# Second mixture of experts: weighted results accumulated into the output by indirect DMA

## The diff under test

The router's probabilities are stored beside each token's row (`l_rows` has 256 + 16 columns), so a gathered row brings its own weight for its expert. VectorE takes that column into `wslot` and multiplies each result by it on the way out of PSUM. The residual is stored to `out` before the experts' results exist, and GpSimd sends each result with an accumulating indirect DMA straight into `out`. Empty rows go to rows behind the output that are cut off. Rows of one DMA are always different tokens, so a shared tail goes out as two DMAs, each with the other half pointed at unused rows, and the scatters of an expert wait until those of the expert before have landed. There are six `y2` buffers instead of three, and the shared tail comes first of an odd expert's three results, not last. `y_choices`, its zeroing, the load of both choices and the last pass over the tiles are gone.

```diff
-            down_units += [(e, [(slice(0, P), e, r * P)]) for r in range(RT1 - 1)]
             if e % 2:
                 down_units.append((e, [(slice(0, P // 2), e - 1, ...), (slice(P // 2, P), e, ...)]))
+            down_units += [(e, [(slice(0, P), e, r * P)]) for r in range(RT1 - 1)]
...
@@ SyncE
-            sp.wait_ge(zeros_made, 1)
-            sp.dma_start(y_choices[0:2 * NT * P, :].rearrange(...), bc(zeros[:, :], 1, 2 * NT)).then_inc(zeros_stored, 16)
+            def store_probs(c):
+                sp.wait_ge(probs2_ready, c + 1)
+                sp.dma_start(l_rows.rearrange(...)[:, :, c, D:DE], probs2[:, c, :, :]).then_inc(probs2_stored, 16)
+            def store_x3(c):
+                sp.wait_ge(x3_done, c + 1)
+                sp.dma_start(out[0:NT * P, :].rearrange(...)[:, :, c, :], x[:, c:NT:TB, :]).then_inc(x3_stored, 16)
...
-            for i in range(3):
-                sp.wait_ge(y2_scattered[i], 16 * len(range(i, len(down_units), 3)))
-            for t in range(NT):
-                sp.dma_start(y_both[:, t, :, :], y_choices[...][:, t]).then_inc(y_both_loaded[t], 16)
-            for t in range(NT):
-                sp.wait_ge(finished, t + 1)
-                sp.dma_start(out[t // TB, t % TB * P:(t % TB + 1) * P, :], x[:, t, :]).then_inc(out_stored, 16)
-            sp.wait_ge(out_stored, 16 * NT)
+            sp.wait_ge(x3_stored, 16 * TB)
+            for i in range(NY2):
+                sp.wait_ge(y2_added[i], 16 * n_adds[i])
@@ GpSimd
+            pool.wait_ge(probs2_stored, 16 * TB)
             def gather_rows(e):
+                if e >= GATHER_AHEAD:
+                    pool.wait_ge(weights_taken, e - GATHER_AHEAD + 1)
...
+            def add_rows(j, to):
+                pool.indirect_dma_start(out, bass.IndirectOffsetOnAxis(ap=to, axis=0), y2[:, j % NY2, :], None,
+                                        compute_op=ALU.add).then_inc(y2_added[j % NY2], 16)
             for e in range(E):
                 if e + GATHER_AHEAD < E:
                     gather_rows(e + GATHER_AHEAD)
-                for j, (at_expert, parts) in enumerate(down_units):
-                    if at_expert == e:
-                        ring.wait_evacuated(pool, ("h2", j))
-                        pool.indirect_dma_start(y_choices, bass.IndirectOffsetOnAxis(ap=y_to[:, j:j + 1], axis=0),
-                                                y2[:, j % 3, :], None).then_inc(y2_scattered[j % 3], 16)
+                units = [j for j, (at_expert, _) in enumerate(down_units) if at_expert == e]
+                if e % 2 == 0 and e:
+                    for j in range(units[0] - RT1, units[0]):
+                        wait_added(pool, j)
+                if e % 2:
+                    ring.wait_evacuated(pool, ("h2", units[0]))
+                    slot = weight_column(units[0])
+                    add_rows(units[0], y_to[:, slot:slot + 1])
+                    for j in range(units[0] - (RT1 - 1), units[0]):
+                        wait_added(pool, j)
+                    pool.wait_ge(y2_added[units[0] % NY2], 16 * (adds_before[units[0]] + 1))
+                    add_rows(units[0], y_to_odd[:, e // 2:e // 2 + 1])
+                for j in units[e % 2:]:
+                    slot = weight_column(j)
+                    ring.wait_evacuated(pool, ("h2", j))
+                    add_rows(j, y_to[:, slot:slot + 1])
@@ VectorE
-            for j, (_, parts) in enumerate(down_units):
-                for on, ex, row0 in parts:
-                    s = ex * RT1 + row0 // P
-                    last = dve.tensor_copy(y_to[on, j:j + 1], to[0:on.stop - on.start, s:s + 1])
+            dve.tensor_copy(y_to[:, :], to)
+            dve.tensor_copy(y_to_odd[0:P // 2, :], to[P // 2:P, odd_tails])
+            dve.tensor_copy(y_to_odd[P // 2:P, :], to[0:P // 2, odd_tails]).then_inc(y_to_ready, 1)
...
+                dve.tensor_copy(wslot[:, first:tail], xg2[:, first % NXG1:tail % NXG1, D + e])
+                dve.tensor_copy(wslot[half, column:column + 1], xg2[0:P // 2, tail % NXG1, D + e:D + e + 1]).then_inc(weights_taken, 1)
...
-                        if j >= 3:
-                            dve.wait_ge(y2_scattered[j % 3], 16 * (j // 3))
+                        if j >= NY2:
+                            wait_added(dve, j - NY2)
                         ring.wait_done(dve, key)
-                        dve.tensor_copy(y2[:, j % 3, :], ring.bank(key)[:, 0:D]).then_inc(ring.evacuated(key), 1)
-            for t in range(NT):
-                dve.wait_ge(y_both_loaded[t], 16)
-                link(dve.scalar_tensor_tensor(x[:, t, :], y_both[:, t, 0, :], weight2[:, t, 0:1], x[:, t, :], ALU.mult, ALU.add))
-                dve.scalar_tensor_tensor(x[:, t, :], y_both[:, t, 1, :], weight2[:, t, 1:2], x[:, t, :], ALU.mult,
-                                         ALU.add).then_inc(finished, 1)
+                        dve.tensor_scalar(y2[:, j % NY2, :], ring.bank(key)[:, 0:D], wslot[:, column:column + 1], None,
+                                          ALU.mult).then_inc(ring.evacuated(key), 1)
```

More of the change, by code:

```diff
@@ L41 @@
 NXG1 = GATHER_AHEAD * RT1
+NY2 = 6
+DE = D + E
+OUT_ROWS = NT * P + NSLOT1 * P
 NYG = 4
@@ L139, in build @@
         kss = sb("kss", [P, 3, TB * H0])
-        weight2 = sb("weight2", [P, NT, 2])
         keep = sb("keep", [P, NT, 2])
@@ L161, in build @@
         etiles = sb("etiles", [P, 3, E])
-        signed16 = sb("signed16", [P, NT, 2], F16)
+        token_one16 = sb("token_one16", [P, NT, 2], F16)
         ecmp = sb("ecmp", [P, 48, E])
@@ L231, in build @@
         h1 = place(at, "h1", [P, 2, FC1, CAP1])
-        y2 = place(at, "y2", [P, 3, D])
-        xg2 = place(at, "xg2", [P, NXG1, D])
+        y2 = place(at, "y2", [P, NY2, D])
+        xg2 = place(at, "xg2", [P, NXG1, DE])
         assert at[0] <= work_at - B * QKV * 4
@@ L236, in build @@
         qkv_last = place(at, "qkv_last", [P, B, QKV])
-        at = [ctx_at]
-        y_both = place(at, "y_both", [P, NT, 2, D])
-        assert at[0] <= work_at
         at = [work_at]
@@ L272, in build @@
         rm = place(at, "rm", [P, 2, B])
-        zeros = place(at, "zeros", [P, D])
         dump_row = place(at, "dump_row", [P, NSLOT1])
         srows = place(at, "srows", [P, 3, NSLOT1])
-        y_to = place(at, "y_to", [P, E * RT1], U32)
+        y_to = place(at, "y_to", [P, NSLOT1], U32)
+        y_to_odd = place(at, "y_to_odd", [P, E // 2], U32)
+        wslot = place(at, "wslot", [P, NSLOT1])
+        probs2 = place(at, "probs2", [P, TB, B, E])
+        assert at[0] <= hT_at + KC * NT * P * 4
         at = [work_at]
@@ L292, in build @@
         h_rows = nc.dram_tensor("h_rows", (NT * P, D), F32).ap()
-        l_rows = nc.dram_tensor("l_rows", (NT * P, D), F32).ap()
-        y_choices = nc.dram_tensor("y_choices", (2 * NT * P + NSLOT1 * P, D), F32).ap()
+        l_rows = nc.dram_tensor("l_rows", (NT * P, DE), F32).ap()
         y_rows = nc.dram_tensor("y_rows", (NSLOT0 * P, D), F32).ap()
@@ L322, in build @@
         rowhot_ready = sem("rowhot_ready")
-        out_stored = sem("out_stored")
         e_loaded = sem("e_loaded")
@@ L363, in build @@
         w_loaded = [sem(f"w_loaded{i}") for i in range(NW)]
-        y2_scattered = [sem(f"y2_scattered{i}") for i in range(3)]
-        zeros_made = sem("zeros_made")
-        zeros_stored = sem("zeros_stored")
+        probs2_ready = sem("probs2_ready")
+        dump_made = sem("dump_made")
+        probs2_stored = sem("probs2_stored")
+        x3_stored = sem("x3_stored")
+        weights_taken = sem("weights_taken")
+        y2_added = [sem(f"y2_added{i}") for i in range(NY2)]
         y_to_ready = sem("y_to_ready")
-        y_both_loaded = [sem(f"y_both_loaded{i}") for i in range(NT)]
-        finished = sem("finished")
         banks = [ring_psum[:, i, :] for i in range(NRING)] + [acc_psum[:, i, :] for i in range(2)]
@@ L471, in build, with wait_added, slot_of, weight_column @@
         for e in range(E):
-            down_units += [(e, [(slice(0, P), e, r * P)]) for r in range(RT1 - 1)]
             if e % 2:
                 down_units.append((e, [(slice(0, P // 2), e - 1, (RT1 - 1) * P), (slice(P // 2, P), e, (RT1 - 1) * P)]))
+            down_units += [(e, [(slice(0, P), e, r * P)]) for r in range(RT1 - 1)]
+        adds_before = []
+        n_adds = [0] * NY2
+        for j, (_, parts) in enumerate(down_units):
+            adds_before.append(n_adds[j % NY2])
+            n_adds[j % NY2] += len(parts)
+        def wait_added(eng, j):
+            eng.wait_ge(y2_added[j % NY2], 16 * (adds_before[j] + len(down_units[j][1])))
+        def slot_of(ex, row0):
+            return ex * RT1 + row0 // P
+        def weight_column(j):
+            _, ex, row0 = down_units[j][1][0]
+            return slot_of(ex, row0)
         def last_down(e):
@@ L987, in _ @@
                                  a["ctx"][b, half * 512:half * 512 + 512, :].rearrange("(t p) d -> p t d", p=P)).then_inc(ctx_n_loaded, 16)
```

(104 more changed lines are left out.)

## What the kernel has to compute

```python
probs = softmax(ln2 @ router_weight.T)              # 2048 tokens, 16 experts
top_p, top_i = top_k(probs, 2)
pos = place of the (token, choice) in its expert's list
keep = pos < cap                                    # cap = 320
buf[expert, pos] += ln2[tok] * keep
h1 = gelu(einsum('ech,efh->ecf', buf, moe_w1))
h2 = einsum('ecf,ehf->ech', h1, moe_w2)
out_ent = h2[exp_idx, pos_c] * (gate * keep)[:, None]
moe_out = zeros((T, H)).at[tok].add(out_ent)        # each token gets two
return hidden_after_attn + moe_out
```

## Baseline

| | |
|---|---|
| time, median of three | 1053.46 us |
| profiled execution, its span | 1053.1 us |
| TensorE (PE) busy | 855.0 us (81%) |
| VectorE (DVE) busy | 752.4 us (71%) |
| ScalarE (ACT) busy | 438.5 us (42%) |
| GpSimd (POOL) busy | 312.7 us (30%) |
| scatters `y_choices<-y,y_to` (L1159) | x40, 40.4 us, mean 1010 ns |
| gathers `xg<-l_rows,source` (L1146) | x48, 49.1 us, mean 1023 ns |
| load `y_both<-y_choices` | x16, 256.0 KB each |
| store `y_choices<-zeros` | x1, 4096.0 KB |

### Its profile

The page is one execution under the profiler, slowest core; times in us unless marked ns, Lnnn a source line. Parts: engine busy times, 40 slices in busy tenths (PEclk is TensorE's granted clock), DMA queues, the critical chain, the costliest instruction groups (busy, mean ns, idle before and its releaser), DMA issues.

```text
span 1053.1 us, 13154 instructions
## 1 busy us (share of the span) xinstructions
PE 855.0 (81%) x4098; PEld 587.3 (56%) x4098; DVE 752.4 (71%) x2073; ACT 438.5 (42%) x844; POOL 312.7 (30%) x355
## 2 busy tenths in 40 slices
PE   3899999999999998769993879869683534999990
PEld 2653576357436643657772446557462433888880
DVE  6688788798889768474544458587868986767665
ACT  1456455645653665342331322322221103676760
POOL 1100010012001100375544881121303326666640
PEclk9899998999999999788997789989796755999995
DMA  7000000000000000337984510000000051465627
GB/s 239 21 1 20 1 21 21 21 1 21 21 0 1 1 21 1 119 147 217 288 232 132 186 51 1 0 1 21 0 21 0 15 185 39 152 211 180 214 73 254
DMA packets 47924, 82.89 MB, mean 79 GB/s; under 512 B 5776, under 2 KB 36496, under 8 KB 47600
## 3 DMA queue, kind: packets, MB, share of 16 engines
q1 hardware_dynamic: 39664, 60.15, 16.7%
q0 software_dynamic: 7760, 20.85, 7.0%
q10 hardware_dynamic: 432, 1.05, 0.3%
HBM read 60.14 MB, written 21.89 MB: 78 GB/s over the span
## 4 chain that ended last, share of the span: by engine, by line
PE 58%; DVE 30%; issue 4%; DMA 3%; ACT 2%; POOL 2%; DVEq 0%; SPq 0%; ACTq 0%; POOLq 0%
PE acc_psum L561 7%; PE ring_psum L550 5%; PE ring_psum L901 4%; PE ring_psum L519 4%; PE ring_psum L551 3%; PE ring_psum L920 3%; PE ring_psum L770 3%; PE ring_psum L789 3%; PE ring_psum L504 2%; PE ring_psum L726 2%; PE acc_psum L726 2%; DVE rden L1603 2%; DVE st L1479 2%; DVE psums L1597 2%; PE ring_psum L799 2%
## 5 line engine op out<-in xcount | busy, mean ns | idle before, releaser
L1597 DVE TENSOR_TENSOR psums<-psums,probs 128x1024 f32<-128x1024 f32 x88 | 107.7, 1224 | 37.9 <-ACT probs L1230 31.6
L1230 ACT ACTIVATE probs<-ring_psum,mbias,rkey 128x512 f32<-128x512 f32 x128 | 92.9, 776 | 59.2 <-PE ring_psum L551 50.0
L561 PE MATMUL acc_psum<-probs,vals 128*64 128x512 f32 x384 | 102.2, 625 | 0.0
L550 PE MATMUL ring_psum<-qhi,kstack 128*128 128x512 f32 x192 | 89.0, 463 | 8.8 <-DVE rden L1603 8.1
L550 PEld LDWEIGHTS ring_psum<-qhi,kstack 128*128 128x128 f32 x192 | 38.3, 200 | 73.6 <-issue 56.3
L551 PE MATMUL ring_psum<-qlo,kstack 128*128 128x512 f32 x192 | 79.4, 413 | 0.0
L1073 POOL TENSOR_SCALAR rowhot<-iota,rrow 128x128 f16<-128x128 f32 x24 | 14.0, 605 | 198.0 <-DVE rtile L1675 198.0
L770 PE MATMUL ring_psum<-ctx_t,uT 128*128 128x512 f32 x100 | 53.2, 676 | 7.3 <-ACT uT L1194 6.2
L1097 POOL DMA_INDIRECT xg<-h_rows,source x47 | 44.7, 951 | 37.4 <-PE ring_psum L718 33.0
L1230 ACT ACTIVATE probs<-ring_psum,lbias,rkey 128x512 f32<-128x512 f32 x64 | 44.8, 780 | 25.6 <-PE ring_psum L551 17.0
L1370 ACT ACTIVATE cprob<-ring_psum,cmax 128x512 f32<-128x512 f32 x25 | 17.0, 683 | 90.0 <-DVE cmax L1817 90.0
(11 more groups left out here) (372 smaller groups left out, 2014.7 us busy)
## 6 DMA issues: line engine op xcount, KB each, us to landing
w<-in_w SPq DMA_DIRECT2D x32, 512.0 KB, 5.2
y_rows<-ysb SPq DMA_DIRECT2D x47, 128.0 KB, 4.5
ctx_in<-in_ctx SPq DMA_DIRECT2D x8, 512.0 KB, 3.9
e_gu<-in_e_gu SPq DMA_DIRECT2D x1, 4096.0 KB, 14.8
ctx_t<-in_ctxT SPq DMA_DIRECT2D x8, 512.0 KB, 5.8
ctx_n<-in_ctx SPq DMA_DIRECT2D x8, 512.0 KB, 5.9
y_choices<-zeros SPq DMA_DIRECT2D x1, 4096.0 KB, 16.6
y_both<-y_choices SPq DMA_DIRECT2D x16, 256.0 KB, 6.3
```

What stands on the lines that cost most here:

```text
L550: pe.matmul(bank, kstack[:, hh, j * P:(j + 1) * P], qhi[:, hh, :], start=True, stop=False)
L561: last = pe.matmul(acc_psum[h * DH0:(h + 1) * DH0, m % 2, :], vals[:, j, (2 * p + h) * DH0:(2 * p + h + 1) * DH0], probs[:, n % 3, h, :], ...
L1230: act.activation(probs[:, n % 3, h, :], ring.bank(key), ACT.Exp, bias=lbias[:, :] if j < TB else mbias[:, b, j - TB:j - TB + 1], scale=rke ...
L1597: dve.tensor_tensor(dst, dst, src, ALU.add).then_inc(psums_added, 1)
```

## On the chip

Run time went up by 3.5%.

The change made the kernel slower: 1090.31 us (median of four runs, 1086.52 to 1093.69) against 1053.28 us on the same chip; the ratio is 1.0346, with a 95% interval of 1.0313 to 1.0379. The profiled execution spans 1087.5 us, 34.4 more than the 1053.1 of before.

The account below looks back on a forecast made before the run. GpSimd was to need 19.1 us per two experts against TensorE's 17.5, so TensorE ends some 7 us later; with an end near 1038 at the old pace, 1038 + 7 = 1045 us, between 1034 and 1060.

Parts of the forecast that it names:

- TensorE bounds the experts before: In the experts before the change: TensorE never rests, two experts take 17.5 us, and GpSimd follows.
- An accumulating issue costs GpSimd what a plain one does: GpSimd, per pair: six gathers and six scatters priced alike, 12 x 1.28 = 15.4 us.
- the other side: Slower case, chance 0.2: dearer accumulating issues or landing in 6 us; pair 22 us, experts 27 us late, end near 1068.
- The second half of a shared tail waits 3.7 us for the first: GpSimd, once a pair: idle until the first half lands, 3.7 us, making 19.1 us against 17.5.
- The other wait: GpSimd, the other wait of one accumulating scatter for another: hidden behind three gathers, so not in the 19.1 us.
- A lag of 1.6 us a pair: Experts: GpSimd falls 1.6 us behind TensorE each pair, up to 11 over seven; TensorE ends some 7 us later.
- The slack: Gathers before the change: one landed at about 940.4 is first used at 944.93, 4.5 us later.
- The part behind the experts shrinks: From 1024.22: tail copy, scatter issues and two landings of 3.7 us, ending near 1038 if the experts keep pace.

## Review

### Why the prediction was wrong

The prediction was 1045 us, between 1034 and 1060; measured were 1090.3. An issue is the time that an indirect DMA keeps GpSimd busy; a landing counts from the start of the issue to the arrival of the data. TensorE's last wait is the one before the last four matmuls of the last shared tail (before the change: before its last results), and what lies up to it is called the experts here.

The main cause of the outcome: GpSimd, not TensorE, sets the pace of the second experts after the change, at 24.0 us for two experts (a pair) where TensorE needs 17.5. In five pairs on end it is idle only in the gaps of 0.30 us before its issues and in one wait a pair. Two costs do that, and each was removed by itself. With plain scatters but all waits kept the span fell from 1087.5 to 1067.8 us; with accumulating scatters to rows of their own, so that GpSimd waits for no landing, it fell to 1058.0; without both TensorE was busy again throughout, and the span was 1037.8 (one run each). Up to TensorE's last wait the waits cost 27 to 28 us and accumulation 19 to 20; together they are 46.6 us, and since the kernel without both reached that point 1.4 us earlier than the kernel before, the experts lost 45.2.

Point by point:

- *TensorE bounds the experts before, at 17.5 us for two.* Right: it was busy 126.94 of 127 us there.
- *An accumulating issue costs GpSimd what a plain one does, 1.28 us with its gap.* Wrong, and the first failed step. It takes 1.60 us, 1.90 with the gap: 6 x 0.6 = 3.6 us in two experts. I had no row for an accumulating issue and took the plain one's as certain in the sum; the doubt stood only in the sentence on the other side. There is more work in it: GpSimd's DMA queue handled 12752 packets, and 8144 when the same scatters were plain, 96 fewer for each of 48. The Trainium skill, "DMA: Bandwidth & Descriptors", section "SWDGE vs HWDGE vs iDMA", says that a DMA issued from GpSimd has its descriptors computed by software there, and that accumulation can be had only from GpSimd. The trace agrees in that each scatter keeps GpSimd busy, 1.60 us with accumulation; by that section the cost could not be moved to another engine, which no run here tried.
- *The second half of a shared tail waits 3.7 us for the first, with nothing to do meanwhile.* The second failed step. The mechanism was right, the size was not: the waits were 4.0 to 8.1 us in the first six pairs, 5.2 on average, and 3.0 to 3.1 in the last two. I priced the landing from the last scatter of the kernel before, 2.44 us in a quiet moment, and that row counts from the start of the issue, which I then added once more. What I left out was the traffic: SyncE loads 2 MB of weights a pair, the first half when the shared tail's matmuls end, the second some 3 us later, so the scatter that must be waited for travels with them. With the loads put one expert later all eight waits were 3.0 to 3.4 us, which shows it. Before the change GpSimd waited for no landing of its scatters. The same page of the Trainium skill, "DMA: Bandwidth & Descriptors", section "Issuing engines are not separate DMA queues", says that transfers issued by different engines end up on the same 16 DMA engines and interleave. The trace agrees: the landing took 4.8 to 8.9 us with the loads under way and 3.8 without.
- *The other wait hides behind three gathers.* Right in the changed kernel, except in the last pair, where no gathers are left (2.9 us), and only while the weight loads stay where they are; with loads one expert later it showed with 2.3 to 5.1 us.
- *A lag of 1.6 us a pair, 11 in all, of which 4.5 are slack.* The form was right, a lag that grows from pair to pair: 24.0 - 17.5 = 6.5 us, seven pairs are 45.5, and 45.2 were measured up to TensorE's last wait. That the two agree so well is partly luck, as the pairs are not equal: TensorE's shared tails began 26.5, 23.8, 23.0, 24.4, 24.4, 23.8 and 18.8 us apart. The slack was read right (the gather in question landed at 940.4), but it bought nothing that can be seen in this sum.
- *The part behind the experts shrinks from 28.9 us to 14.* It shrank to 18.1. Four scatters with one landing between them were there as said, and the last landing was seen 14.1 us after TensorE's last wait (1083.5 - 1069.4), partly by luck: scatters priced too low and a landing priced with its issue twice cancelled. What was missing is 4.0 us in which the program waits for an instruction of GpSimd at the closing barrier, told in the last section.
- *The other side: dearer issues or a landing of 6 us, 22 us a pair, 1068.* Both came, not one, and with them 24 us a pair. A range that ended at 1060 gave this too little room, since neither price had a row behind it.

### What to carry to other kernels

When work moves from an engine's tail to another engine's steady state, add up that other engine's whole program for one period, waits included, with prices measured for exactly that kind of instruction; when the sum comes near the period of the bounding engine (here 19.1 against 17.5), an unmeasured price decides the outcome. A landing that nobody waits for in the old kernel must be priced for the moment when it will be waited for, with the transfers that the same event releases. Moving a wait or a load elsewhere in a closed loop of engines only helps if it meets nothing there, and both attempts here met something.

### What the runs showed that was not expected

The end of the kernel is set by GpSimd's DRAIN, an instruction that the engines' programs have at the closing barrier. Its rows, the kernel before and the kernel after (queue, instruction, duration in ns, start in us):

```profile
L110 POOLq DRAIN  x1: 11067/11067/11067, 1029.0 to 1029.0; - x1
```

```profile
L113 POOLq DRAIN  x1: 11092/11092/11092, 1076.2 to 1076.2; - x1
...
L113 SPq DRAIN  x1: 7/7/7, 1083.5 to 1083.5; - x1
```

GpSimd's drain takes 11.1 us from about the time of its last scatters. Before, it ended at 1040.1, hidden behind the last pass over the tiles, and the program ended at 1053.1. After, SyncE had seen the last landing and stood at the barrier at 1083.5, but GpSimd's drain ended at 1087.3 and the program at 1087.5. It is the same in all six kernels here whose last work is a scatter: the drain takes 10.4 to 11.2 us, and the program ends 0.2 to 0.3 us behind it. With plain scatters to rows of their own the drain ran from 1027.2 for 10.4 us and the span was 1037.8, 7 us behind SyncE's last wait. Counted from the start of the last issue these programs end after 8.2 to 8.3 us (accumulating) or 9.6 us (plain), not with the landing. What the drain does in that time, no run tells.

TensorE pays for its pauses twice. In the changed kernel its mean granted clock from 893 to 1020 us is 0.89, between its levels of 1.2 and 2.4 GHz, against 1.00 before, and the sixteen matmuls of a shared tail take 3.61 us in the chain after a wait for gathered rows (granted clock 0.50, the level of 1.2 GHz), where they took 1.88 before (1.00, that of 2.4). As long as GpSimd is the slower engine this costs nothing that can be seen. Behind the last gathers it does, because TensorE is in the chain from there to its last wait. Of the chain of the changed kernel:

```profile
1048.99 3.61 PE ring_psum L943 x16
1052.60 3.83 PE ring_psum L937 x24
...
1060.95 3.06 PE ring_psum L937 x24
```

That is 1.7 + 0.8 = 2.5 us of the 45.2, and 1.9 in the same place of the kernel with plain scatters and all waits; above they are part of what the waits cost. With the gathers moved between the halves of the tail, 24 matmuls took 5.34 us after a pause of 3.2 us, at a granted clock of 0.51, and 3.14 without one.
